# Causal second-order attention: scores from on-chip rows in two or three terms, and half of the keys through a summed state

**Profiler page.** The page is one execution under the profiler, slowest core; times in us unless marked ns, Lnnn a source line. Parts: engine busy times, 40 slices in busy tenths (PEclk is TensorE's granted clock), DMA queues, the critical chain, the costliest instruction groups (busy, mean ns, idle before and its releaser), DMA issues. The chain is left out here.

```text
span 572.1 us, 10567 instructions; the slowest of 8 cores (557.1 to 572.1 us)
## 1 busy us (share of the span) xinstructions
PE 501.2 (88%) x3500; PEld 272.6 (48%) x3500; DVE 408.7 (71%) x982; ACT 444.1 (78%) x756; POOL 179.7 (31%) x223
## 2 busy tenths in 40 slices
PE   3855999999999999999999998985889999895765
PEld 1621333333343433343334444453678788783554
DVE  2512565458878478875887759648799999988676
ACT  1443999999989999989998943953589899884564
POOL 9001122011221022210222102005676676756335
PEclk9957999999999999999999998996799999998899
DMA  7999879899878889868794137000000000000000
GB/s 193 229 134 240 205 170 174 167 138 168 182 166 156 119 172 196 186 134 155 107 152 59 21 96 213 2 1 0 0 2 2 2 1 2 1 2 1 0 2 18
DMA packets 22264, 56.76 MB, mean 99 GB/s; under 512 B 6209, under 2 KB 8642, under 8 KB 21954
## 3 DMA queue, kind: packets, MB, share of 16 engines
q1 hardware_dynamic: 22178, 56.03, 49.3%
q10 hardware_dynamic: 32, 0.07, 0.1%
HBM read 34.84 MB, written 17.04 MB: 91 GB/s over the span
## 5 line engine op out<-in xcount | busy, mean ns | idle before, releaser
L576 ACT ACTIVATE att_probs<-att_slot 128x1024 f32<-128x1024 f32 (+2 forms) x296 | 255.7, 984 | 20.9 <-PE att_slot L435 19.5
L473 PE MATMUL att_sums<-att_probs,att_v_strips 128*32 128x512 f32 (+3 forms) x1536 | 153.5, 497 | 0.0
L435 PE MATMUL att_slot<-att_q_rows,att_k_rows 49*128 49x512 f32 (+3 forms) x768 | 119.9, 399 | 17.8 <-DMA att_k_rows<-parts 8.1
L738 DVE SCALAR_TENSOR_TENSOR att_probs<-att_probs,att_causal 128x256 f32<-128x256 f32 x192 | 100.3, 560 | 32.0 <-ACT att_probs L576 31.8
L435 PEld LDWEIGHTS att_slot<-att_q_rows,att_k_rows 49*128 49x128 f32 x768 | 59.9, 188 | 129.9 <-ACT att_probs L576 82.1
L841 POOL TENSOR_TENSOR att_probs<-att_probs 128x1024 f32<-128x1024 f32 (+1 forms) x24 | 44.2, 1843 | 227.2 <-DVE att_probs L732 227.2
L473 PEld LDWEIGHTS att_sums<-att_probs,att_v_strips 128*32 128x32 f32 x1536 | 34.7, 109 | 49.7 <-issue 31.8
L646 DVE SCALAR_TENSOR_TENSOR att_lo<-att_slot,att_hi 128x1024 fp32r<-128x1024 f32 x16 | 19.6, 1225 | 36.3 <-ACT att_hi L561 36.3
L732 DVE COPY att_probs<-att_slot 128x1024 f32<-128x1024 f32 (+1 forms) x24 | 22.9, 956 | 23.4 <-PE att_slot L435 23.4
L561 ACT ACTIVATE att_hi<-att_slot 128x1024 fp32r<-128x1024 f32 x16 | 16.4, 1026 | 28.5 <-PE att_slot L391 16.7
L707 DVE TENSOR_TENSOR y_strips<-att_sums,att_before 128x512 f32<-128x512 f32 x32 | 21.9, 688 | 13.6 <-PE att_sums L473 13.6
(11 more groups left out here) (253 smaller groups left out, 861.5 us busy)
## 6 DMA issues: line engine op xcount, KB each, us to landing
att_q_rows<-parts SPq DMA_DIRECT2D x96, 128.0 KB, 4.3
att_k_rows<-parts SPq DMA_DIRECT2D x96, 128.0 KB, 7.2
parts<-att_hi SPq DMA_DIRECT2D x16, 512.0 KB, 4.6
parts<-att_lo SPq DMA_DIRECT2D x16, 512.0 KB, 6.5
den<-in_xT SPq DMA_DIRECT2D x4, 512.0 KB, 7.5
rec_x_in_tok<-in_x SPq DMA_DIRECT2D x4, 512.0 KB, 7.1
num<-y_strips SPq DMA_DIRECT2D x63, 32.0 KB
den<-y_strips SPq DMA_DIRECT2D x63, 32.0 KB
```

What stands on the lines that cost most here:

```text
L435: mm = nc.tensor.matmul(slot[:, to:to + queries.stop - queries.start], k_rows[gi % 2][rows, h, keys], q_rows[gi % 2][rows, h, queries], st ...
L473: mm = nc.tensor.matmul(sums[STRIP * h:STRIP * h + STRIP, from_:to], v_strips[:, j, HPG * gi + h, :], probs[i % RING][:, h, from_ - lo_:to ...
L576: nc.scalar.activation(probs_of(m), scores_of(g, m), ACT.Square).then_inc(squared, 1)
L738: nc.vector.scalar_tensor_tensor(diag, diag, 1.0, causal[:, None, :].to_broadcast([P, n_heads_of(m), P]), ALU.add, ALU.mult).then_inc(prob ...
```

**Old kernel.**

- timed executions: 575.56 and 634.04 us (median 604.8)
- the profiled execution's own time: 573.9 us
- its span, slowest core (core 0); the eight cores: 572.1 us; 557.1 to 572.1 us
- granted clock of TensorE, mean of each core: 0.953 to 0.966
- busy over the span: TensorE, ScalarE, VectorE, GpSimd: 88%, 78%, 71%, 31%
- moved by DMA: 56.76 MB

**Reference program.**

```python
q = (hidden_states @ Wq.T).reshape(b, t, NUM_HEADS, FEATURE_DIM).transpose(0, 2, 1, 3)
k = (hidden_states @ Wk.T).reshape(b, t, NUM_HEADS, FEATURE_DIM).transpose(0, 2, 1, 3)
v = (hidden_states @ Wv.T).reshape(b, t, NUM_HEADS, HEAD_DIM).transpose(0, 2, 1, 3)
q = taylor_feature_map(q)      # 1, x / 2, x_i^2 / (4 sqrt 2), x_i x_j / 4 for i < j
k = taylor_feature_map(k)
kv = jnp.cumsum(k[..., None, :] * v[..., :, None], axis=2)
y = jnp.einsum('bhtD,bhtdD->bhtd', q, kv)
z = jnp.cumsum(k, axis=2)
denom = jnp.sum(q * z, axis=-1, keepdims=True) + EPS
y = y / denom
```

**Patch.** Attention alone is rewritten; the groups stay the same. Keys are near or far. For the second half of the queries the first half of the keys is far: no scores are made, and instead 153 features of each key (136 products of two of the 17 terms "1 and the 16 features", and 17 more) are made by GpSimd, summed against the values by TensorE over the four tiles (`sum_states`), turned by two transposes (`turn_in`, `turn_states`, `turned_out`), and multiplied by the squares of 153 sums of query terms (`score_far`, `score_over`, `add_far`). The near keys (20 pairs of tiles for each head in place of 36) are scored in five "quads" of four heads x 512 columns. Each quad takes two of the three PSUM slots; its four heads stand in four row tiles of 32 rows. In place of one matmul over 49 rows, each piece takes two accumulating matmuls over 32 or 16 rows. Query and key rows of eight heads stay in SBUF, and their parts are put in place by copies of 16 rows from SBUF to SBUF. The 1 of (1 + s)^2 is now the bias of the square. The squares that VectorE and GpSimd shared are gone. The projections and values of a sequence are made while the one before is worked on, two sequences of input being held in a buffer of their own, and the divisions, norms and value copies stand in a new order.

```diff
-TILE_ORDER = (0, 7, 1, 6, 2, 5, 3, 4)
...
+TERMS = 1 + FEAT
+SHIFTS = FEAT // 2
+TERMS_AGAIN = TERMS + SHIFTS
+PAIRS = SHIFTS * TERMS
+FEATURES = PAIRS + TERMS
+OVER = FEATURES - P
...
-        probs = [sb(f"probs{n}", [P, HPG, T - min(TILE_ORDER[n::RING]) * P]) for n in range(RING)]
...
+        row_tiles = [slice(STRIP * h, STRIP * (h + 1)) for h in range(HPG)]
+        q_rows, k_rows = ([[sb(f"{n}_rows{k}{place}", [P, T], F32R) for place in range(UNIT_GROUPS)] for k in range(2)] for n in "qk")
+        k_lo, k_lo_second = [sb(f"k_lo{k}", [P, T], F32R) for k in range(2)], sb("k_lo_second", [P, T], F32R)
+        q_lo = sb("q_lo", [P, T], F32R)
+        probs = [sb(f"probs{n}", [P, HPG, BANK]) for n in range(RING)]
...
-        tile = lambda i: TILE_ORDER[i]
-        width = lambda i: T - tile(i) * P
-        halves_of = lambda i: [a for a in range(HALVES) if tile(i) * P < (a + 1) * BANK]
-        from_of = lambda i, a: max(tile(i) * P, a * BANK)
-        width_of = lambda i, a: (a + 1) * BANK - from_of(i, a)
...
+        FAR = 2
+        QUADS = (((0, 0, 512),), ((1, 128, 256), (3, 384, 128), (1, 384, 128)), (), ((4, 512, 512),), ((2, 256, 256), (6, 768, 256)),
+                 ((5, 640, 256), (7, 896, 128), (5, 896, 128)))
+        DIAGONALS = (1, 2, 0, 1, 2, 2)
...
+        USERS = [("q", 0), ("k", 0), ("values", 0), ("tok", 0), ("before", 0), *(("quad", (0, 0, pair)) for pair in range(HPG // 2))]
         for g in range(N_GROUPS):
...
+            quad = lambda q: [("quad", (g, q, pair)) for pair in range(HPG // 2)]
+            USERS += [*quad(1), *next_rows(g), *quad(FAR), ("over", g), *quad(3), *quad(4), *(("turn", b) for b in turned_batch(g)),
+                      *(("tok", b) for b in next_batch(g, TOKEN_GROUP)), *(("out", b) for b in finished_batch(g)),
+                      *(("values", b) for b in next_batch(g, VALUE_GROUP)), *quad(5),
+                      *(("quad", (g + 1, 0, pair)) for pair in range(HPG // 2) if g + 1 < N_GROUPS),
+                      *(("before", b) for b in next_batch(g, VALUE_GROUP))]
...
-            def rows(g):
...
-                PAIR = HPG // 2 * FEAT
-                for k, (stacked, twice, once) in enumerate(((q_rows, (0, 1), 2), (k_rows, (1, 2), 0))):
-                    n = N_PARTS * b + 2 * (gi // 2) + k
-                    sp.wait_ge(parts_out[n % STAGES], 2 * LOADED * (n // STAGES + 1))
-                    for pair in range(2):
-                        here = slice(HPG * FEAT * (gi % 2) + PAIR * pair, HPG * FEAT * (gi % 2) + PAIR * (pair + 1))
-                        low, high = (parts[n, part, here].rearrange("(h f) t -> f h t", f=FEAT) for part in (1, 0))
-                        rows_of = lambda blk, count=1: slice(pair * TILE_ROWS + 1 + FEAT * blk, pair * TILE_ROWS + 1 + FEAT * (blk + count))
-                        for blk in twice:
-                            sp.dma_start(stacked[gi % 2][rows_of(blk), :, :].bitcast(F32), high).then_inc(rows_in[gi % 2], LOADED)
...
+            def move_rows(kind, n):
...
+                    sp.wait_ge(moved, before_this * LOADED)
+                sp.wait_ge(low_done, rows_at(kind, n) + 1)
+                if kind == "q":
+                    sp.wait_ge(high_done, high_to("q", n) + 1)
+                    for h in range(HPG):
+                        sp.dma_start(rows[0][then(h), :].bitcast(F32), q_lo[first(h), :].bitcast(F32)).then_inc(moved, LOADED)
+                        sp.dma_start(rows[1][first(h), :].bitcast(F32), q_lo[then(h), :].bitcast(F32)).then_inc(moved, LOADED)
+                elif n == 0:
+                    sp.wait_ge(high_done, high_to("k", 0) + 1)
+                    for h in range(HPG):
+                        sp.dma_start(rows[0][then(h), :].bitcast(F32), rows[0][first(h), :].bitcast(F32)).then_inc(moved, LOADED)
+                        sp.dma_start(rows[1][first(h), :].bitcast(F32), rows[1][then(h), :].bitcast(F32)).then_inc(moved, LOADED)
+                else:
+                    for h in range(HPG):
+                        sp.dma_start(rows[1][then(h), :].bitcast(F32), rows[0][then(h), :].bitcast(F32)).then_inc(moved, LOADED)
+                        sp.dma_start(rows[1][first(h), :].bitcast(F32), rows[0][then(h), :].bitcast(F32)).then_inc(moved, LOADED)
+                    sp.wait_ge(moved, (before_this + 2 * HPG) * LOADED)
...
+            def parts_of(g, h, tile, start, width):
+                unit, place = g // UNIT_GROUPS % 2, g % UNIT_GROUPS
+                both, keys, queries = row_tiles[h], slice(tile * P, (tile + 1) * P), slice(start, start + width)
+                yield k_rows[unit][place][both, keys], q_rows[unit][place][both, queries]
+                if place == 0:
+                    high = slice(STRIP * h, STRIP * h + HEAD_ROWS)
+                    yield k_lo[unit][high, keys], q_rows[unit][place][high, queries]
                 else:
...
-            def score(g, m):
-                i, a, heads = BLOCKS[m]
-                gi, keys = g % GROUPS, slice(tile(i) * P, (tile(i) + 1) * P)
-                queries = slice(from_of(i, a), (a + 1) * BANK)
-                slot = slot_of("block", N_BLOCKS * g + m)
...
-                    for n, rows in enumerate(row_tiles):
-                        to = n * BANK + one_of * (BANK // 2)
-                        mm = nc.tensor.matmul(slot[:, to:to + queries.stop - queries.start], k_rows[gi % 2][rows, h, keys],
-                                              q_rows[gi % 2][rows, h, queries], start=True, stop=True)
...
+            def score(g, q):
+                for pair in range(HPG // 2):
+                    slot_free(pe, "quad", (g, q, pair))
+                if q == 0:
+                    unit = g // UNIT_GROUPS
+                    pe.wait_ge(low_done, 2 * (unit + 1))
+                    pe.wait_ge(rows_moved, moves_to(unit) * LOADED)
+                    if g % UNIT_GROUPS:
+                        pe.wait_ge(second_done, unit + 1)
+                to = 0
+                for tile, start, width in QUADS[q]:
+                    for term, heads in enumerate(zip(*(parts_of(g, h, tile, start, width) for h in range(HPG)))):
+                        for h, (keys, queries) in enumerate(heads):
+                            pair, bank = divmod(h, 2)
+                            mm = nc.tensor.matmul(slot_of("quad", (g, q, pair))[:, bank * BANK + to:bank * BANK + to + width], keys, queries,
+                                                  start=(term == 0), stop=(term == 1))
+                    to += width
                 mm.then_inc(scores_ready, 1)
...
+            def score_far(g):
+                unit, place = g // UNIT_GROUPS % 2, g % UNIT_GROUPS
+                for pair in range(HPG // 2):
+                    slot_free(pe, "quad", (g, FAR, pair))
+                for h in range(HPG):
+                    pair, bank = divmod(h, 2)
+                    mm = nc.tensor.matmul(slot_of("quad", (g, FAR, pair))[:, halves[bank]], sums_of_two[row_tiles[h], :],
+                                          q_rows[unit][place][row_tiles[h], halves[1]], start=True, stop=True)
+                mm.then_inc(scores_ready, 1)
...
+            def score_over(g):
+                unit, place = g // UNIT_GROUPS % 2, g % UNIT_GROUPS
+                slot_free(pe, "over", g)
+                nc.tensor.matmul(slot_of("over", g)[:, halves[0]], sums_over[:, :], q_rows[unit][place][:, halves[1]],
+                                 start=True, stop=True).then_inc(scores_ready, 1)
...
+            def sum_states(g):
+                gi = g % GROUPS
+                pe.wait_ge(features_done, 2 * g + 2)
+                pe.wait_ge(strips_done, g + 1)
+                if g >= 1:
+                    pe.wait_ge(sums_read[1], g)
+                for t in range(FAR_TILES):
+                    for h in range(HPG):
+                        mm = nc.tensor.matmul(sums[row_tiles[h], BANK:BANK + FEATURES], v_strips[:, t, HPG * gi + h, :], features[:, t * HPG + h, :],
+                                              start=(t == 0), stop=(t == FAR_TILES - 1), tile_position=(0, STRIP * h))
+                mm.then_inc(state_summed, 1)
...
+            def turn_states(g):
+                pe.wait_ge(state_out, 2 * g + 1)
+                if g == 0:
                     pe.wait_ge(rec["w_in"], len(REC_LOADS) * LOADED)
...
+            def add_values(g, q):
+                gi = g % GROUPS
+                if q == 0:
                     pe.wait_ge(strips_done, g + 1)
...
+                    if g >= 1:
+                        pe.wait_ge(sums_read[0], g)
+                pe.wait_ge(masked, masks_to(g, q))
+                to = 0
+                for tile, start, width in QUADS[q]:
+                    for h in range(HPG):
+                        mm = nc.tensor.matmul(sums[row_tiles[h], start:start + width], v_strips[:, tile, HPG * gi + h, :],
```

(187 more changed lines are left out.)

649 lines of the change are left out of this document (254 added, 395 removed).

**Estimate beforehand.** Attention was taken as bounded by ScalarE, with TensorE close behind, and by TensorE after the change. From 574 us, 11 came off the groups and 17 off the start, giving 546 us; range 512 to 578.

**Outcome.** Run time went up by 9.2%.

| | before | changed |
|---|---|---|
| median of the timed executions | 575.14 us (10) | 627.52 us (11), lowest 623.49 |
| ratio, with its 95% interval | | 1.092 (1.088 to 1.096) |
| spans of the eight cores, profiled execution | 557.1 to 572.1 us | 607.7 to 624.3 us |
| moved by DMA | 56.76 MB | 25.50 MB |

The account below looks back on a forecast made before the run.

Parts of the forecast that it names:

- ScalarE has 14.8 us a group: Attention: 12.5 squares of 1,024 columns, 12.3 us at 984 ns, plus row copies about 1.5 and sequence work about 1 us.
- Four row tiles in flight make the scores cheap enough: TensorE's scores in attention: four heads at a time in place of two, 4.7 us a group if they overlap, 9.4 otherwise.
- The start is 17 us shorter: Before attention: rows that stay on chip instead of going through DRAM let it start at about 30 us, not 47.
- What lies behind attention keeps its time: The stages after attention were forecast to take the same time as before.
- I don't expect to get below it: 17.0 a group: Attention: TensorE becomes the bound at about 17 us a group, 0.7 less than before, 11 us over 15 groups.
- The way to slower that it named: Attention: row tiles don't overlap more, narrow pieces add weight loads, quads wait for slots; 19.5 us a group, kernel 590; slower 0.14.

**Why the prediction was wrong.**

The forecast was 546 us, faster, with 512 to 578 us as the range; the kernel took 627.5. Its sum was: a group of 17.0 us in place of 17.7, and 17 us less at the start. The 17.7 should have been 17.8, which changes little.

**The main cause of the outcome** is two waits that the change puts in, one in nearly every group and one in every second, and that hide each other. (a) GpSimd makes the products of the far keys in one instruction of 4.28 us, and VectorE's masks, which read two SBUF tensors, stand still while it runs: one in nearly every group took 3.92 us in place of 0.68, all of them 125.8 us in place of the 85.1 that they take with one eighth of the products. (b) The query rows of the next eight heads stood in the queue of transfers behind eight transfers of sums, at 0.6 us an issue, which puts them back by about 5 us; TensorE stood idle for them seven times, 17.2 us in all. Around such waits TensorE's clock fell, to a mean of 0.92 over attention where it was 0.99 before. With GpSimd's products cut to one eighth the kernel took 606.8 us, 606.2 at the lowest; with the query rows issued ahead of the sums, 598.3 at the lowest; with both, 552.1 at the lowest, against 623.5 for the lowest of the changed kernel. So they cost 71 us together, more than the 17 and 25 that each gives back alone. Part of the surplus is the clock: with either wait alone removed its mean over attention is 0.92 and 0.93, and TensorE is busy for 263.6 and 256.1 us there; with both removed it is 1.00 and 244.7 us, against 263.3 in the changed kernel. How much of the 71 us is the clock's wasn't measured apart.

The kernel of 552.1 us leaves out seven eighths of the products and gives a wrong result; it measures the two waits and is no faster attention. The fastest kernel here that does all of the changed kernel's work took 598.3 us, slower than the kernel before. That the held masks, and nothing else about the products, are wait (a) rests on the traces: nothing waited for the products themselves. All of the products without both waits wasn't measured.

Point by point:

- **ScalarE has 14.8 us a group: held as a sum, by two sizes that cancel.** With both waits gone it has 14.9. But the squares take 13.4 us of a group (168.7 + 33.9 + 11.0 over 16) where 12.3 were forecast, and the rest 1.6 in place of 2.5, which is luck. 984 ns was the mean of a line that held smaller blocks too; a square of 1,024 columns took 1053 ns before, and takes 1112 now. Where these last 59 ns come from wasn't tried.
- **Four row tiles in flight make the scores cheap enough: held.** With both waits gone TensorE was busy for 16.0 us of a group, where about 17 was forecast.
- **The start is 17 us shorter: 4 us too much, for the same missing term.** The sums are first read 13.1 us sooner. A mask is held for 3.9 us ahead of them, at 41.96 us; with GpSimd's products cut to one eighth they are read 17.4 us sooner, at 47.6.
- **What lies behind attention keeps its time: held.** 240.5 us against 240.4.
- **"I don't expect to get below it: 17.0 a group": here it failed.** That took the fullest engine's work as the length of a group. It counted ScalarE and TensorE and gave GpSimd, VectorE and the queue of transfers no term at all. In the changed kernel a group took 21.6 us. With the two waits removed, the first by leaving products out, it took 17.3 us, and the kernel 552 us at the lowest, 6 us from the forecast: the 17.0 was near to what ScalarE and TensorE need, and a group was not bound by them.
- **The way to slower that it named** (row tiles don't overlap, narrow pieces add weight loads, each quad waits for its slots: 590 us) was not the one that came. With three slots still in place and all pieces as narrow, the kernel without the two waits got to 552 us. Its price was off as well: 19.5 us a group with 17 us less at the start adds up to some 584 us, not 590.

The materials for the missing terms were in the trace and the code before. GpSimd needed 1843 ns for squares of at most 1,024 columns, so 2,176 columns had to be a long instruction. That it would hold the masks could be read too, from the masks' own line (min, median and max ns):

```profile
L738 DVE SCALAR_TENSOR_TENSOR att_probs<-att_probs,att_causal x192: 409/426/1265, 35.9 to 329.4; 128x256 f32<-128x256 f32 x128, 128x512 f32<-128x512 f32 x64
```

Twelve masks of 256 columns started while GpSimd multiplied, took 1.26 us in place of 0.42, and ended 0.28 us after its instruction. And the queue of transfers had an order that the change turned round: the kernel before issued the rows of the next group ahead of the last group's sums, the changed one behind them.

**What to carry to other kernels.**

Sum every engine and every queue for a group, and then ask of each long instruction who is held while it runs; a long GpSimd product beside VectorE work on two SBUF operands belongs where VectorE has nothing urgent. Cut in short pieces it holds each instruction less (masks of 1171 ns in place of 1579), but as long as the rows came late that left the pace of the groups as it was (323.2 against 323.7 us). In a queue that issues in order, what the bottleneck engine waits for goes ahead of what is needed later, but not if it isn't ready itself, since it then blocks all behind it: with the query rows alone ahead of the sums the kernel gained 25 us, with the key rows too, which weren't ready, 9. When one fix brings less than its trace promises, look at what the other waits did: here one wait removed nearly doubled the other (16.4 to 30.8 us), and GpSimd's products cut to one eighth together with all rows ahead of the sums gave one and a half times the sum of what each gave alone (44.8 against 29.8 us).

**What was not expected of the hardware.**

- A VectorE instruction with two SBUF inputs that meets GpSimd's product isn't slowed in proportion but held to its end: 3.92 us for 0.68 us of work, in 15 of 16 groups. In the same 4.28 us an instruction with one input in PSUM took its usual 0.25 us. Not every GpSimd instruction holds it: two masks that started within a one-input one of 2.84 us (L879) took their usual 1.2 us each.
- A copy of 16 rows of 4 KB from SBUF to SBUF occupies the issuing queue for about 0.6 us, as does a transfer of 8 rows, and lands 2.3 us after its issue. The bytes moved by DMA fell from 56.76 to 25.50 MB, and the DMA engines' share from 0.8 to 0.27 over attention, while the rows came late: the queue was the limit, not the bytes.
